# A four-stage Transformer kernel: the experts of 14 batches computed at the end of the first stage, those of the last two in the filling of the third, and fewer filler matmuls in the first batch

**Profiler page.** How to read it: one execution, slowest core, us unless ns; L and a number is a source line. 1 busy time by engine, 2 the same in 40 slices (tenths; PEclk the granted TensorE clock), 3 DMA queues, 4 the chain that set the end, 5 groups by cost and what they waited for, 6 DMA issues and landing times.

```text
span 995.1 us, 23284 instructions
## 1 busy us (share of the span) xinstructions
PE 921.6 (93%) x6583; PEld 783.8 (79%) x6583; DVE 749.5 (75%) x2325; ACT 546.5 (55%) x1298; POOL 414.4 (42%) x588
## 2 busy tenths in 40 slices
PE   5999999999987879999999999977999997999995
PEld 4656666666655669999999999977889886999995
DVE  3477777777753546888888888888888788888884
ACT  1487888878784433444344434434556532666663
POOL 2031312122210023455345434544876561677776
PEclk9999999999999899999999999999999998999998
DMA  7575758475700430001000100000133464778775
GB/s 224 153 179 141 190 124 195 123 199 130 185 1 22 140 112 29 29 28 55 27 27 27 55 27 27 29 6 27 44 114 87 164 206 117 128 124 133 127 129 70
DMA packets 91813, 98.44 MB, mean 99 GB/s; under 512 B 14992, under 2 KB 85472, under 8 KB 91744
## 3 DMA queue, kind: packets, MB, share of 16 engines
q1 hardware_dynamic: 77504, 79.11, 29.2%
q0 software_dynamic: 13680, 17.84, 10.5%
q10 hardware_dynamic: 560, 0.66, 0.2%
HBM read 30.18 MB, written 59.01 MB: 90 GB/s over the span
## 4 chain that ended last, share of the span: by engine, by line
PE 56%; DVE 5%; POOL 1%; issue 1%; ACT 1%; DMA 0%; POOLq 0%; DVEq 0%; ACTq 0%
PE c_out L1451 3%; PE c_turned L1462 3%; PE c_mlp L1455 3%; PE c_hidden L1455 3%; PE c_hidden L1457 3%; PE c_hidden L1456 3%; PE c_mlp L1457 3%; PE c_mlp L1456 3%; PE m_gate L2297 3%; PE m_gate L2299 3%; PE m_gate L2298 3%; PE c_cross L1451 3%; PE c_scores L1451 2%; PE m_router L2215 1%; PE c_turned L1451 1%; PE m_gate L2238 1%
## 5 line engine op out<-in xcount | busy, mean ns | idle before, releaser
L1798 POOL DMA_INDIRECT out<-early_weights,aim x71 | 110.5, 1556 | 58.1 <-DVE weight L2161 27.1
L1267 ACT ACTIVATE f_hidden<-c_hidden,f_b 128x256 f32<-128x256 f32 x128 | 53.8, 471 | 66.1 <-PE c_hidden L1457 66.0
L1455 PE MATMUL c_mlp<-f_w_hi,f_hidden_hi 128*128 128x256 f32 x256 | 80.7, 315 | 8.1 <-DVE f_hidden_lo L1385 8.0
L1773 POOL DMA_INDIRECT sorted_rows<-m_z,slot_i x64 | 69.7, 1089 | 36.3 <-issue 18.4
L1455 PE MATMUL c_hidden<-y2T_hi,f_w_hi 128*128 128x256 f32 x256 | 77.7, 304 | 0.0
L536 ACT ACTIVATE probT<-ps_scores,exp_bias 77x1024 f32<-77x1024 f32 x64 | 67.6, 1106 | 13.4 <-PE ps_scores L751 13.4
L1456 PE MATMUL c_hidden<-y2T_lo,f_w_hi 128*128 128x256 f32 x256 | 72.8, 285 | 0.0
L1457 PE MATMUL c_hidden<-y2T_hi,f_w_lo 128*128 128x256 f32 x256 | 72.8, 284 | 0.0
L1457 PE MATMUL c_mlp<-f_w_hi,f_hidden_lo 128*128 128x256 f32 x256 | 72.5, 283 | 0.0
L1456 PE MATMUL c_mlp<-f_w_lo,f_hidden_hi 128*128 128x256 f32 x256 | 72.4, 283 | 0.0
L448 POOL TENSOR_SCALAR rs<-mv 128x2 f32<-128x2 f32 x16 | 6.5, 407 | 153.2 <-DVE mv L641 153.2
(11 more groups left out here) (382 smaller groups left out, 3145.6 us busy)
## 6 DMA issues: line engine op xcount, KB each, us to landing
sorted_rows<-no_row SPq DMA_DIRECT2D x15, 2340.0 KB, 11.7
m_z<-sorted_rows SPq DMA_DIRECT2D x71, 130.0 KB
early_weights<-expert_chunks SPq DMA_DIRECT2D x8, 640.0 KB, 4.4
combT<-combineT_all SPq DMA_DIRECT2D x16, 256.0 KB, 2.3
slT<-slots_all SPq DMA_DIRECT2D x16, 256.0 KB, 2.5
out<-x_all SPq DMA_DIRECT2D x8, 512.0 KB, 6.4
x_all<-x SPq DMA_DIRECT2D x15, 256.0 KB, 11.0
f_w_stage<-L_xattn_w SPq DMA_DIRECT2D x4, 512.0 KB, 3.5
```

The lines of the kernel that those rows point to most:

```text
L1267: last = act.activation(hf[:, q % 2, j, :], psH[:, q % 2, j, :], ACT.Relu, bias=fb1[:, c_:c_ + 1])
L1455: pe.matmul(out, lh, rh, start=start, stop=False, skip_group_check=shared)
L1773: pool.indirect_dma_start(out=sorted_rows[:, :], in_=zn[:, b % 3, t, :], in_offset=None, out_offset=bass.IndirectOffsetOnAxis(ap=slot_i[:, ...
L1798: pool.indirect_dma_start(out=self.out[:, :], in_=xo[:, i % XO, :], in_offset=None, compute_op=ALU.add, out_offset=bass.IndirectOffsetOnAx ...
```

**Starting point.**

| what | before |
|---|---|
| times of three runs, us | 994.23, 996.74, 996.77 |
| profiled execution, us | 996.85 |
| its span, us | 995.1 |
| TensorE busy | 921.6 us, 93% |
| VectorE busy | 749.5 us, 75% |
| ScalarE busy | 546.5 us, 55% |
| GpSimd busy | 414.4 us, 42% |
| span left on the chain that ended last, TensorE | 56% |
| weight stages, 512 KB each | 4 loads, 3.5 us to land |

**Reference program.**

```python
x = x + tanh(g_xattn[0]) * L0_xattn(layernorm(x), ctx_1024)      # 16 heads, 77 context rows
x = x + tanh(g_ffn[0]) * L0_ffn(layernorm(x))                    # soft mixture of experts, below
x = x + tanh(g_xattn[1]) * L1_xattn(layernorm(x), ctx_1024)      # self, cross, then an MLP 256-1024-256
x = x + tanh(g_ffn[1]) * L1_ffn(layernorm(x))                    # 8 experts, the best 2 of each token

# L0_ffn: 16 experts with 16 slots each in every batch, 64 hidden features
dispatch, combine = softmax(logits, axis=1), softmax(logits over all slots)
slot_in  = einsum('bnd,bnes->besd', xn, dispatch)
h        = gelu(einsum('besd,edh->besh', slot_in, w1) + b1)
slot_out = einsum('besh,ehd->besd', h, w2) + b2
out      = einsum('besd,bnes->bnd', slot_out, combine)
```

**Patch.**

`phase_b` is gone. The hidden half of the experts (w1, Gelu) for the first 14 batches (`FIRST`) is issued in the last two batches of `phase_a`, at the places of the fillers `busy_late`. The eight Gelus stand in ScalarE's order behind the last batch's `disp_out`. The eight output pairs (w2) follow the whole pipeline, 224 columns wide; ScalarE moves out the odd experts and VectorE the even ones (the same loop as before, with `slots_of` and `rows_out`).

```diff
+        FW = FIRST * NS0
+
+        def slots_of(k, e):
+            return SL[:, k, 0:FIRST, e * NS0:(e + 1) * NS0]
+
+        def rows_out(q, i, k):
+            return psS[:, 2 * (q % 2) + i, k * FW:(k + 1) * FW]
...
                 act.copy(disp[:].rearrange("p k s -> p (k s)"), psR[:]).then_inc(dt_ev.sem, 1)
+                if isinstance(b, int) and b == NB - 1:
+                    for q in range(0, PAIRS):
+                        expert_hidden_out(q)
+
+            def expert_hidden_out(q):
+                if q == 0:
+                    act.wait_ge(experts_in.sem, 16 * len(expert_loads))
+                act.wait_ge(h_mm.sem, q + 1)
+                act.activation(hT[:, q], psS[:, q // 2, (q % 2) * FW:(q % 2 + 1) * FW], ACT.Gelu, bias=b1[:, q:q + 1]).then_inc(h_ev.sem, 1)
+
+            def expert_odd_out(q):
+                e = 2 * q + 1
+                act.wait_ge(o_mm.sem, q + 1)
+                for k in range(KD):
+                    last = act.activation(slots_of(k, e), rows_out(q, 1, k).rearrange("p (b s) -> p b s", s=NS0), ACT.Identity,
+                                          bias=b2[:, k, e:e + 1])
+                last.then_inc(odd_ev.sem, 1)
...
+            for q in range(PAIRS):
+                expert_odd_out(q)
...
+            for q in range(PAIRS):
+                e = 2 * q
+                if q == 0:
+                    dve.wait_ge(experts_in.sem, 16 * len(expert_loads))
+                dve.wait_ge(o_mm.sem, q + 1)
+                for k in range(KD):
+                    last = dve.tensor_scalar(slots_of(k, e), rows_out(q, 0, k).rearrange("p (b s) -> p b s", s=NS0), b2[:, k, e:e + 1],
+                                             None, ALU.add)
+                last.then_inc(even_ev.sem, 1)
```

```diff
                 last.then_inc(sc_mm.sem, 1)
-                busy_first(b, 6)
+                busy_first(b, 1 + u // 2)
...
                 last.then_inc(mt_mm.sem, 1)
-                busy_first(b, 4)
+                busy_first(b, 3)
...
                 last.then_inc(ts_mm.sem, 1)
-                busy_first(b, 8)
+                busy_first(b, 2 if w else 6)
...
+            half = lambda i: slice(i * H0, (i + 1) * H0)
+
+            def expert_hidden(*pairs):
+                for q in pairs:
+                    if q == 0:
+                        need(pe, exp_done, NB - 1)
+                        need(pe, sl_ev, FIRST - 1)
+                        pe.wait_ge(experts_in.sem, 16 * len(expert_loads))
+                    for k in range(KD):
+                        for i in range(2):
+                            last = mm(psS[half(i), q // 2, (q % 2) * FW:(q % 2 + 1) * FW], w1[:, k, q, half(i)], slots_of(k, 2 * q + i),
+                                      k == 0, k == KD - 1)
+                    last.then_inc(h_mm.sem, 1)
+
+            def expert_outputs(q):
+                if q < 2:
+                    pe.wait_ge(h_ev.sem, 4 * (q + 1))
+                else:
+                    pe.wait_ge(even_ev.sem, q - 1)
+                    pe.wait_ge(odd_ev.sem, q - 1)
+                for k in range(KD):
+                    for i in range(2):
+                        last = mm(rows_out(q, i, k), w2[half(i), q, k * P:(k + 1) * P], hT[half(i), q, :])
+                last.then_inc(o_mm.sem, 1)
+
+            def meanwhile(b, previous, last):
                 if isinstance(b, int) and b >= NB - 2:
-                    busy(pe, psS[:, 0, 0:P], ident[:], last if b == NB - 1 else previous)
+                    expert_hidden(*(last if b == NB - 1 else previous))
 
...
-                busy_late(b, 0, 2)
+                meanwhile(b, (), (3,))
...
-                busy_late(b, 0, 3)
+                meanwhile(b, (), (4, 5))
...
-                busy_late(b, 0, 2)
+                meanwhile(b, (), (6,))
...
-                busy_late(b, 5, 5)
+                meanwhile(b, (0,), (7,))
...
-                busy_late(b, 1, 2)
...
-                busy_late(b, 3, 0)
+                meanwhile(b, (1, 2), ())
...
-            busy(pe, psH[(PAIRS - 1) % 2][:, 0:P], self.ident[:], 8)
+                expert_outputs(q)
```

```diff
+            def load_stage(n):
+                if n >= 2:
+                    sp.wait_ge(wl_done.sem, n - 1)
+                sp.dma_start(stage(n, stages[n][0]), stages[n][0]).then_inc(wst_in.sem, 16)
+                sp.wait_ge(wst_in.sem, 16 * (n + 1))
+
+            sp.dma_start(*row_loads[0]).then_inc(rows_in.sem, 16)
+            load_stage(0)
+            load_stage(1)
+            for dst, src in row_loads[1:]:
+                sp.dma_start(dst, src).then_inc(rows_in.sem, 16)
             load(0)
             sp.wait_ge(fill_done.sem, 1)
             load_ctx(0)
             load(1)
+            load_stage(2)
+            load_stage(3)
+            need(sp, eo_ev, 0)
             for n in range(SC):
...
                 reuse(act, mix_mm, b)
                 act.copy(flat(so), psT[:]).then_inc(so_ev.sem, 1)
+                if first(b):
+                    weight_hi(0)
+                    need(act, es_done, 0)
+                    act.activation(eh, ehs, ACT.Gelu).then_inc(eh_ev.sem, 1)
+
+            def weight_hi(n):
+                act.wait_ge(wst_in.sem, 16 * (n + 1))
+                act.copy(stages[n][1], stage(n, stages[n][0])).then_inc(wh_done.sem, 1)
 
             def yT_out(b):
                 need(act, yt_mm, b)
                 reuse(act, sa_mm, b)
                 act.copy(flat(yT), psT[:]).then_inc(yt_ev.sem, 1)
+                if first(b):
+                    weight_hi(1)
...
                    .then_inc(sa_exp.sem, 1)
+                if first(b):
+                    weight_hi(2)
+                    weight_hi(3)
...
                 dve.tensor_tensor(diag, diag, spread(cmask[:].rearrange("p (a q) -> p a q", a=1), 1, 2), ALU.mult)\
                    .then_inc(sa_mask.sem, 1)
+                if first(b):
+                    weight_lo(1)
...
                 scale("la", b, y1, 0)
+                if first(b):
+                    weight_lo(3)
...
+            def weight_lo(n):
+                src, hi, lo = stages[n]
+                dve.wait_ge(wh_done.sem, n + 1)
+                dve.tensor_tensor(lo, stage(n, src), hi.bitcast(F32), ALU.subtract).then_inc(wl_done.sem, 1)
+
             def mean_3(b):
                 mean("l3", b)
+                if first(b):
+                    need(dve, eh_mm, 0)
+                    dve.tensor_tensor(ehs, psE, spread(eb1[:].rearrange("p (q a) -> p q a", a=1), 2, (NB - FIRST) * NS0), ALU.add)\
+                       .then_inc(es_done.sem, 1)
+                    weight_lo(0)
 
             def mean_a(b):
                 mean("la", b)
+                if first(b):
+                    need(dve, eo_mm, 0)
+                    for k in range(KD):
+                        bias = eb2[:, k, :].rearrange("p (a q i c) -> p i a q c", a=1, i=2, c=1)
+                        into = SL[:, k, FIRST:NB, :].rearrange("p b (q i s) -> p i b q s", i=2, s=NS0)
+                        for i in range(2):
+                            last = dve.tensor_tensor(into[:, i], psEO[i][:, k], spread(spread(bias[:, i], 3, NS0), 1, NB - FIRST), ALU.add)
+                    last.then_inc(eo_ev.sem, 1)
+                    weight_lo(2)
...
+                    dve.wait_ge(rows_in.sem, 16 * len(row_loads))
...
-                if isinstance(b, int) and b == 0:
-                    busy_early(b, 8)
+                if first(b):
+                    for q in range(PAIRS):
+                        for k in range(KD):
+                            for i in range(2):
+                                e = 2 * q + i
+                                last = mm(psE[half(i), q, :], ew1[:, k, q, half(i)], SL[:, k, FIRST:NB, e * NS0:(e + 1) * NS0],
+                                          k == 0, k == KD - 1)
+                    last.then_inc(eh_mm.sem, 1)
                     need(pe, lns["l3"]["mvd"], b)
                     busy_early(b, 6)
                     need(pe, lns["l3"]["rss"], b)
                     busy_early(b, 3)
 
+            def last_outputs(b, *pairs):
+                if not first(b):
+                    return
+                need(pe, eh_ev, 0)
+                for q in pairs:
+                    for k in range(KD):
+                        for i in range(2):
+                            last = mm(psEO[i][:, k, :, q, :], ew2[half(i), q, k * P:(k + 1) * P],
+                                      eh[half(i), q, :].rearrange("p (b s) -> p b s", s=NS0))
+                if pairs[-1] == PAIRS - 1:
+                    last.then_inc(eo_mm.sem, 1)
+
             def turn_y(b):
                 need(pe, lns["l3"]["done"], b)
                 turn4(psT, y).then_inc(yt_mm.sem, 1)
-                busy_early(b, 1, 1)
+                last_outputs(b, 0, 1)
 
...
-                busy_early(b, 3)
+                last_outputs(b, 2, 3, 4)
...
-                busy_early(b, 3, 4)
+                last_outputs(b, 5, 6, 7)
```

(51 more changed lines are left out.)

**Forecast.** The prediction took a chain of dependent steps, not TensorE's throughput, to bound the kernel where the change acts. Its terms, -11 (border), +4 (filling) and -3 (first batch), summed to -10 us, or 987 us, range 980 to 994.

**After the run.** New time over old: 0.995, so faster.

The changed kernel took 989.13 us (median of five runs, 987.24 to 994.24) against 994.32 us for the kernel before (median of five runs, 994.23 to 996.77); the ratio is 0.995 with a 95% interval of 0.9925 to 0.9974. It is faster by 5.2 us, where 9.7 were forecast. The profiled execution of the changed kernel is its slowest run, 994.24 us with a span of 992.3; its mean granted clock was 0.975, against 0.984 in the two quickest runs (988.07 and 987.24 us) and 0.987 in the trace before. So its terms are read with the clock beside them.

A forecast was written before the change was run, and what follows sets the result against it.

The forecast's parts named there:

- one term far too small: Third stage's first batch, taking in the weight split: 4 us lost was forecast.
- the first batch: First stage: fewer fillers behind the score steps and row maxima; 4 us would go, 3 us gain taken.
- the weight split: Moves into the third stage's first batch: four casts of 1.04 us enter ScalarE's order, VectorE gets the subtractions.
- The border: Last slot inputs to third stage's start: 23.1 us shrink to 12, as hidden halves replace fillers; 11 us gained.
- The filling: Third stage's start: added casts, subtractions and weight loads that wait for reused buffers; 4 us lost.
- the fourth cast: Third stage, ScalarE: stands ahead of the second batch's slot copy, holding ScalarE back; its load takes 3.5 us to land.
- a falling clock as its way to a slower kernel: ScalarE, held by weight loads, stops TensorE; clock low through whole filling, +14 us, first batch gains nothing: 1000 us; slower 0.06.
- the four score steps: First batch: each carries 12 filler records, 1.60 us, against row maxima of 0.80 us; with fewer, 4 us would go.

**Why the forecast had the side right and one term far too small.**

**The main cause of the gain is the first batch.** With only the first batch's fillers reduced, the old kernel went from 994.66 to 990.31 us; with only those fillers put back, the changed kernel took 994.93 us, as long as the kernel before the change. So nearly all of the gain of 5.2 us is the shorter first batch. The experts, most of the change's code, brought nothing that these runs can tell from zero: with the fillers put back, so with only the experts and the weight split moved, the ratio was 1.0012 (0.9984 to 1.0039). Of the 11.9 us they won at the stage border, 9.8 went into a longer filling of the third stage.

**The border: 11 us forecast, 11.9 measured.** This step held. The distance from the last slot inputs to the start of the third stage fell from 23.1 to 11.2 us. The Gelus with their table load took 4.1 us, and an output pair about 1 us; two engines evicting did keep up.

**The filling: 4 us lost was forecast, 9.8 were.** The filling is the time from the third stage's start to its first MLP product, 35.8 us before and 45.6 after. This is the step that failed. The mechanism was named: the fourth cast stands in ScalarE's order ahead of the second batch's slot copy, and waits for a load that reuses a buffer. The only wait that was given a size was the load's own, 3.5 us to land once its buffer is free; the time until it could be issued had no term. The third load was issued 9.5 us after its buffer was free (336.70 to 346.17), because SyncE's queue is a list too: seven loads of row constants, three pairs of batch and context loads, and a wait for one of them to land stood ahead of it. Of the 9.6 us from the first row load on, 6.5 went to issuing these 13 transfers at 0.33 to 0.69 us each, and 2.5 to the wait. The Trainium skill, in "DMA: Bandwidth & Descriptors", section "Issuing engines are not separate DMA queues", calls the time it takes to initiate a DMA usually small beside the DMA itself. Transfer by transfer the trace agrees: these loads took 2.9 us or more from issue to landing in the median, where the view gives it. But thirteen issues in one queue add up, to more than the 4.2 us that a load into this buffer took to land in the median.

With the casts and subtractions moved behind later steps, and every load as late as before, the filling took 36.8 us against 45.6, and the kernel 979.48 us (ratio 0.9824). With the weight loads ahead of the batch loads it took 41.3 us, and the kernel 983.97. In both of these traces 1.2 to 1.3 us of the difference lie ahead of anything that the edits touch: the first batch's combine products took 1.99 us, and 3.44 at a lower clock in the changed kernel's trace. So about 7.6 us of the 9.8 were the waiting, and about 2.2 are left for the added work; that is an estimate from these differences. How the waiting divides between ScalarE's list and VectorE's is not shown.

**What the wait did to the clock.** TensorE stood 7.78 us for the second batch's slot copy, and its granted clock was 0.51 of full speed (the 1.2 GHz level) from 350 to 360 us; the combine products behind it then took 3.78 us. With the casts moved, TensorE stood 0.45 us, the clock was full there and the products took 1.99. The Trainium skill says in "TensorE: Matmul & The Clock Gate", section "HAM oscillation", that waiting for a DMA between groups of matmuls can cost the clock, so that the next group starts cold. The traces agree, with a wait for a copy that itself waited for a load. The forecast had a falling clock as its way to a slower kernel: that came true in this one stretch and not through the whole filling. The products lost 1.8 us by it, but from their start to the first MLP product it took 18.4 us with the low clock and 18.1 with the full one, so little of that need have reached the path.

**The first batch: 3 us forecast, 4.4 and 5.8 measured,** with its fillers alone reduced in the old kernel, and with them put back in the changed one. In the traces the first batch's dispatch copy, the step that dates it, moved from 64.2 us before the change to 58.1 in the run with the weight loads moved ahead, where the clock stayed up: by 6.1. The forecast expected 4 us from the four score steps and took one off because the clock might rise later. The steps behind the four score steps started 4.6 us earlier (25.02 us against 29.62; 0.3 of that stood before them already). Another 1.5 us lie further on, where the fillers became fewer as well, and the forecast had no term for these. The clock rose no later: the products of the first score step took 0.62 us and those of the second 0.41 in both traces. In the changed kernel's own trace it fell later on, from 46.5 to 52.5 us, and the copy came at 60.4 us.

**Why the total is smaller than these terms.** Without the clock losses of the first stage, they would be 6.1 + 11.9 - 9.8 = 8.2 us gained. In the trace of the changed kernel, 2.3 us of the first batch went to the clock as above. Another loss lay at the fifteenth batch, whose turn took 19.48 us at half the clock, and 15.54 before the change. That is 3.9 us, and what remains is 2 us; the spans differ by 2.8, as the last batch gained 0.6. The five runs line up with their clocks: 0.975 gave 994.24 us, 0.979 gave 990.31 and 989.13, 0.984 gave 988.07 and 987.24. The last two are 6.3 and 7.1 us under the kernel before, near the 8.2 of the sum. That the total came out so near the forecast is in part luck: the filling lost 5.8 us more than forecast, while the border and the first batch brought more than forecast.

**What to carry to other kernels.**

When work moves into the first turn of a pipeline, follow every in-order list it enters, the queue that issues the transfers too: a step that waits for a transfer holds all that stands behind it on its engine. Put the consumer of a late transfer behind the steps that the next iteration needs, or issue the transfer ahead of those that nobody needs yet; here the first was worth about 7.6 us of filling, and the second about 3. Filler matmuls cost what they delay where they stand in a chain: with fewer of them the first batch was 6.1 us shorter. When they are taken out, read the clock behind them: it fell at 46.5 us in one trace and not in another.

**What was not expected of the hardware.**

TensorE's clock fell to half in some executions and not in others, at the same place of the same instructions. In the profiled run of the changed kernel it fell from 288 us on in the fifteenth batch. In the profiled runs that only reordered loads or casts of the third stage it did not, though the first stage is the same to the instruction, and TensorE was as busy ahead of that place: 1.60 + 0.77 us of the four from 284 us on in the changed kernel, 1.25 + 1.12 us of the four that answer to them with the loads reordered. The batch took 19.48 us with the fall, and 15.51 without it. The same two outcomes seem to lie in the times of one kernel: with the weight loads moved ahead, three runs took 982.16 to 984.26 us at mean clocks of 0.986 to 0.988, and one 990.22 at 0.977. The windows of the run with the loads reordered:

```profile
282.00:284.00 2.00, 1.25 (x12) 0.42 (x4) 0.79 (x3) 1.32 (x6) 0.22 (x1) 1.00 0.01 4
284.00:286.00 2.00, 1.12 (x9) 1.15 (x10) 0.69 (x1) 2.00 (x3) 0.72 (x1) 1.00 0.00 0
286.00:288.00 2.00, 1.52 (x13) 0.48 (x11) 0.56 (x1) 1.32 (x4) 0.00 (x0) 1.00 0.00 0
```

What decides it stays open.

The output products of the last two batches, 64 rows deep, were started two at a time, as the timeline of the changed kernel shows: a `c_cross` and a `c_mlp` record start within 0.01 us of each other, and the next two 0.12 us later.

```profile
339.78 0.29 PE L1485 MATMUL c_cross<-y2b,early_weights 64*128 64x32 f32 x1
339.79 0.29 PE L1485 MATMUL c_mlp<-y2b,early_weights 64*128 64x32 f32 x1
339.91 0.27 PE L1485 MATMUL c_cross<-y2b,early_weights 64*128 64x32 f32 x1
339.92 0.27 PE L1485 MATMUL c_mlp<-y2b,early_weights 64*128 64x32 f32 x1
```
